# Reordering four ScalarE instructions per tile: exponential of z before the rounding, softplus before the shift

## What was changed

In ACT's loop the exponential of z (`exp_z`) comes ahead of the rounding of the next tile (`round_q`), and the softplus ahead of the shift. In the last steps the whole gate, too, then stands ahead of the rounding. No instruction is added, removed or altered, and no other engine's program changes.

```diff
             for c in range(C0, nt + LAG):
-                if c + F - 1 < nt:
-                    round_q(c + F - 1)
                 if LT - 1 <= c < nt:
                     gate(c - LAG)
                 if c < nt:
                     exp_z(c)
                 if c + F - 1 < nt:
+                    round_q(c + F - 1)
+                if c < nt:
+                    softplus(c)
+                if c + F - 1 < nt:
                     shift(c + F - 1)
                 if c + F + 3 < nt:
                     log_var(c + F + 3)
-                if c < nt:
-                    softplus(c)
                 if c < LT - 1:
                     gate_exp(c - LAG)
```

## The program it belongs to

```python
xn = layernorm(x)                                  # rows of 1024
# layer 1: because B and C don't depend on d, the sum over n is one number per row
B = xn @ W2 + b2;  C = xn @ W3 + b3                # 16 columns each
delta = softplus(xn @ W1 + b1)                     # z = xn @ W1 + b1
s = xn * delta * sum_n(B * C)
# layer 2: Hadamard rotation, 4-bit rounding per row, ternary weight
xh = xn @ H
scale = max(|xh|, per row) / 7
xq = clip(round(xh / scale), -8, 7) * scale
o = xq @ ternary(weight).T
out = x + s * silu(o)
```

## The kernel as it stood

| quantity | value |
|---|---|
| median time of 3 runs | 305.45 us |
| the profiled execution's own time | 306.31 us |
| its span, slowest core | 304.5 us (cores 302.6 to 304.5) |
| mean granted TensorE clock, per core | 0.974 to 0.988 |
| PE (TensorE matmuls) busy | 266.1 us, 87% |
| ACT (ScalarE) busy | 267.4 us, 88% |
| DVE (VectorE) busy | 261.3 us, 86% |
| POOL (GpSimd) busy | 146.2 us, 48% |
| chain that ended last, by engine | PE 72%, DMA 8%, DVE 7%, issue 6%, ACT 3%, POOL 3% |

### Profiler output for the unedited kernel

How to read it: one execution, slowest core, us unless ns; L and a number is a source line. 1 busy time by engine, 2 the same in 40 slices (tenths; PEclk the granted TensorE clock), 3 DMA queues, 4 the chain that set the end, 5 groups by cost and what they waited for, 6 DMA issues and landing times.

```text
span 304.5 us, 6525 instructions; the slowest of 8 cores (302.6 to 304.5 us)
## 1 busy us (share of the span) xinstructions
PE 266.1 (87%) x1715; PEld 135.0 (44%) x1715; DVE 261.3 (86%) x629; ACT 267.4 (88%) x327; POOL 146.2 (48%) x175
## 2 busy tenths in 40 slices
PE   0245759899999999999999999999999999999990
PEld 0135537444444444444444444444444444444440
DVE  2677989899999999999999999999999997777555
ACT  1498797799999999999999999999999999899983
POOL 8510001355555555555555555555666666533330
PEclk9999997999999999999999999999999999999996
DMA  6999885359798977989878999879997665633053
GB/s 145 271 256 207 239 244 178 71 137 202 205 184 222 171 235 206 210 207 199 219 207 123 266 150 286 195 166 231 160 216 220 88 190 81 187 115 103 2 173 138
DMA packets 73239, 55.60 MB, mean 183 GB/s; under 512 B 62579, under 2 KB 62835, under 8 KB 73204
## 3 DMA queue, kind: packets, MB, share of 16 engines
q1 hardware_dynamic: 70468, 47.79, 67.4%
q0 software_dynamic: 2736, 7.41, 10.0%
HBM read 25.37 MB, written 16.78 MB: 138 GB/s over the span
## 4 chain that ended last, share of the span: by engine, by line
PE 72%; DMA 8%; DVE 7%; issue 6%; ACT 3%; POOL 3%; DVEq 0%; ACTq 0%; POOLq 0%
PE psO L254 34%; PE psZ L239 31%; DMA W1c<-w 8%; PE psH L277 4%; PE psZ L267 3%; POOL W1c L771 1%; DVE st L547 1%; ACT lo L437 1%; ACT ez L423 1%; DVE tlt L680 1%; ACT eo L433 1%; POOL p L774 1%; DVE p L650 1%; DVE p L635 0%; DVE mx L591 0%
## 5 line engine op out<-in xcount | busy, mean ns | idle before, releaser
L254 PE MATMUL psO<-ternT,xqT 128*128 128x512 bf16 x512 | 120.5, 379 | 0.0
L239 PE MATMUL psZ<-W1c,xnT 128*128 128x512 bf16 x496 | 112.1, 379 | 0.0
L846 POOL TENSOR_TENSOR p<-xb,p 128x1024 f32<-128x1024 f32 x30 | 70.7, 2357 | 12.6 <-DVE p L635 12.5
L254 PEld LDWEIGHTS psO<-ternT,xqT 128*128 128x128 bf16 x512 | 47.7, 97 | 53.2
L239 PEld LDWEIGHTS psZ<-W1c,xnT 128*128 128x128 f16 x496 | 47.3, 98 | 51.7
L818 POOL TENSOR_SCALAR xn<-xb,rs,nm 128x1024 f16<-128x1024 f32 x28 | 33.5, 1195 | 50.1 <-DVE wq L581 50.0
L591 DVE TENSOR_REDUCE mx<-psH 128x1 f32<-128x1024 f32 x32 | 39.1, 1223 | 16.3 <-PE psH L277 16.3
L547 DVE BATCH_NORM_STATS2 st<-xb 128x6 f32<-128x512 f32 x64 | 40.8, 680 | 5.1 <-DMA xb<-x 5.1
L433 ACT ACTIVATE eo<-psO,nsa 128x1024 f32<-128x1024 f32 x31 | 34.5, 1114 | 8.4 <-PE psO L254 8.4
L635 DVE SCALAR_TENSOR_TENSOR p<-psO,ncc,qd 128x1024 f32<-128x1024 f32 x31 | 39.6, 1279 | 0.7 <-DVE qd L628 0.7
L410 ACT ACTIVATE xqm<-psH,c,ninv 128x1024 bf16<-128x1024 f32 x32 | 38.1, 1190 | 2.3 <-DVE ninv L599 2.3
(11 more groups left out here) (83 smaller groups left out, 285.3 us busy)
## 6 DMA issues: line engine op xcount, KB each, us to landing
out<-p SPq DMA_DIRECT2D x31, 512.0 KB, 4.5
xb<-x SPq DMA_DIRECT2D x30, 512.0 KB, 5.1
W1c<-w POOLq DMA_DIRECT2D x8, 256.0 KB, 21.2
p<-wf POOLq DMA_DIRECT2D x4, 512.0 KB, 15.0
xb<-x POOLq DMA_DIRECT2D x2, 512.0 KB, 10.8
wfx<-wf POOLq DMA_DIRECT2D x2, 512.0 KB, 28.1
eo<-wf POOLq DMA_DIRECT2D x1, 512.0 KB, 21.2
lo<-wf POOLq DMA_DIRECT2D x1, 512.0 KB, 26.9
```

The source lines that it names most:

```text
L239: last = pe.matmul(psZ[:, h * 512:(h + 1) * 512], xnT[t % NXT][:, ic * 128:(ic + 1) * 128], W1c[ic][:, h * 512:(h + 1) * 512], start=(ic = ...
L254: last = pe.matmul(o[:, h * 512:(h + 1) * 512], xqT[t % NQT][:, ic * 128:(ic + 1) * 128], ternT[:, ic * DM + h * 512:ic * DM + (h + 1) * 512],
L846: g.tensor_tensor(p[t % NP][:], xb[t % NX][:], p[t % NP][:], ALU.subtract).then_inc(gD, 1)
```

## Expected

The prediction took a loop through ACT's rounding to set the 7.80 us tile, with TensorE's own 7.55 us as the next period. About 28 tiles at 0.25 us give 7.0 us: 305.45 - 7.0 = 298.5 us, range 296.8 to 302.5.

## On the chip

The edit saved 2.7% of the run time.

The kernel takes 297.29 us (median of 4 runs) against 305.31 us for the kernel before, timed beside it. The ratio is 0.9725, 95% interval 0.9698 to 0.9753: 8.0 us faster. In one of the four runs, 321.85 us, two cores were granted a TensorE clock of 0.89 instead of 0.98 to 0.99, and runs of that kind are left out of every ratio here. The profiled execution took 296.53 us; its slowest core spans 295.0 us, against 304.5 us.

What follows compares the result with a forecast made beforehand.

Steps and rivals of the forecast that it cites:

- The loop: Output's second half, gate exponential, logarithm, gate, rounding, exponential of z, B/C, second half set the 7.80 us tile; rounding's 1.09 us leaves.
- What stops the gain: On TensorE, the stand of 0.25 us per tile goes and its own 7.55 us becomes the period.
- The exponential would start 3.7 us after z does: On ACT, the exponential waits for z alone (matmuls 184.61 to about 188.06), starting near 188.3 and ending near 189.3.
- ACT fits, barely: ACT, idle 0.26 us a tile, needs at most about 7.54 us, within TensorE's 7.55 us.
- The rival: later transposes hold TensorE up: Shift about 1.5 us later delays SyncE's transpose and queue; TensorE waits some 0.2 us a tile: about 311 us; slower 0.07.
- The size: Whole kernel: 7.0 us saved, from 305.45 to 298.5 us.
- about 28 tiles at 0.25 us: In the tile loop, TensorE's 0.25 us stand saved in about 28 tiles gives 7.0 us.
- head and tail keep their lengths: The stretches before and after the steady tiles were to stay as long as before.

## Review

### Why the prediction was right

The main cause of the 8.0 us: in the old order TensorE stood still for about 0.25 us in every tile, because the small B/C matmuls waited for ACT's exponential of z, and that stood behind the rounding in ACT's program. In the trace of before they start 0.14 or 0.15 us after that exponential's end in all 30 tiles of the loop; with the change they start 0.27 to 0.45 us after it. Two measurements show that this wait cost the time. With the change, the time from the output's first half to the B/C matmuls fell from 1.98 to 1.72 us and the tile from 7.80 to 7.55 us. With ACT's order left alone and the B/C matmuls placed 1.73 us later in TensorE's program, so that they found the exponential done, the tile took 7.55 us too and the kernel 297.77 us against 306.44 us, as much of a gain as the change gave. With the softplus alone moved, which leaves the rounding in front of the exponential, it took 306.24 us: no gain, which fits but is weaker evidence, because that order also costs ACT 0.25 us a tile.

Point by point:

- *The loop.* The forecast said that the period is set by a loop: output's second half, gate, rounding, exponential of z, B/C, second half. Right. From start to start the links are 1.20 us for the gate's first exponential, 1.21 for its logarithm, 0.96 for its last exponential, 1.09 for the rounding, 1.16 for the exponential of z, 0.20 for B/C and 1.98 for the second half with its release: 7.80 us, the period.
- *What stops the gain.* It said that of the 1.09 us taken out only 0.25 us would be seen, since TensorE's own 7.55 us then binds. Right: between 60 and 260 us TensorE shows 200.00 us busy of 200.00, and the tile took the same 7.55 us in three kernels with different orders on ACT or TensorE (the change, the B/C matmuls placed later, the logarithm in the softplus' place). Sixteen matmuls of 512 columns take 189.66 - 186.20 = 3.46 us, 0.216 us each. The Trainium skill (page "TensorE: Matmul & The Clock Gate", section "Wait — 56ns, not 53.3ns?") gives 215.7 ns from start to start at the 2.4 GHz level; the trace agrees.
- *The exponential would start 3.7 us after z does.* It starts 189.92 - 186.20 = 3.72 us after, released by z and no longer by the rounding.
- *ACT fits, barely.* Right for this order, but for a reason that the forecast didn't give. It read ACT's need, at most 7.54 us, off the old order's idle time and treated it as fixed. It depends on the order. With the exponential alone moved, rounding and shift become neighbours, the shift waits for the rounding's result, ACT's turn is 7.70 us and the kernel takes 302.0 us. With the softplus between them, ACT needs about 7.45 us (7.55 less the 0.11 us by which the exponential of z now waits for z: 1.07 us behind the gate's start, against 0.96 where ACT is the limit). So the second move of the change, worth nothing alone, is worth 0.15 us a tile on top of the first. It need not be the softplus: with the short logarithm of the variance in that place the kernel took 298.05 us. The forecast had no term for this; that the change moved the softplus as well was, as far as the forecast goes, luck, worth that 0.15 us a tile.
- *The rival: later transposes hold TensorE up.* It was to cost some 0.2 us a tile and didn't. The shift does come 1.5 us later in the tile (192.87 - 186.20 = 6.67 us after z's start, against 189.79 - 184.61 = 5.18), but in the steady stretch TensorE doesn't wait for it. In the last tile alone it waits for the transpose behind the shift. The shift in the timeline of before, and that wait in the timeline of after:

```profile
189.79 1.05 ACT L419 ACTIVATE xqb<-xqm 128x1024 bf16<-128x1024 bf16 x1
```

```profile
284.03 3.61 PE L254 MATMUL psO<-ternT,xqT 128*128 128x512 bf16 x16 [0.56 <-DMA xqT<-xqb]
```

- *The size: 7.0 us forecast, 8.0 measured.* The mis-sized term is "about 28 tiles at 0.25 us", with "head and tail keep their lengths". The first tile gave 1.17 us, not 0.25: in the old order its rounding waits for VectorE's first scale, and the exponential of z, although z was done, waited behind it. The rounding and the B/C matmuls show this in the timeline of before:

```profile
55.20 1.20 ACT L410 ACTIVATE xqm<-psH,c,ninv 128x1024 bf16<-128x1024 f32 x1 [2.33 <-DVE ninv L599]
...
57.47 0.35 PE L267 MATMUL psZ<-W23s,xnT 128*128 128x32 bf16 x8 [1.02 <-ACT ez L423]
```

The 27 tiles after it gave 7.24 us instead of 6.75. Twice ACT pauses 0.42 us ahead of the gate's last exponential in both kernels. Before, each pause went round the loop and lengthened its tile to 8.08 us; after, the loop has slack. One such pause in the timeline of before, then one in that of after, where TensorE keeps 216.41 - 208.86 = 7.55 us across it:

```profile
218.33 1.06 ACT L443 ACTIVATE sg<-lo 128x1024 f16<-128x1024 f32 x1 [0.42 <-ACT lo L437]
```

```profile
208.86 3.62 PE L239 MATMUL psZ<-W1c,xnT 128*128 128x512 bf16 x16
...
211.80 1.06 ACT L443 ACTIVATE sg<-lo 128x1024 f16<-128x1024 f32 x1 [0.42 <-ACT lo L437]
```

To the 1.17 and 7.24 us come 0.41 us gained between tiles 29 and 31 and 0.19 us lost behind them. These are four terms of one profiled pair, 8.6 us together; the medians differ by 8.0, so a single term holds to a few tenths at best.

### What to carry to other kernels

When an engine is 87% busy and yet seems to be the limit, compare, group by group, the time from one start to the next with what the matmuls in between need: a quarter microsecond repeated in every tile, nearly always too short to show as idle time, was here most of 8.0 us out of 305. Follow that wait round until it comes back to its start; if the sum of the links is the period, then whatever is queued inside the loop without belonging to it can go elsewhere, and the gain is the distance to the next limit (here 0.25 us), not the length of what was taken out (1.09 us). The next limit moves with the order too: where an engine has no slack, keep an instruction from standing right behind the one whose result it reads on the same engine, and put an independent one between.

### What the runs showed of the hardware that was not expected

Two large ACT instructions of which the second reads the first's output start 1.34 us apart, 0.14 us after the end of the first (1.20 us); if the second is independent they start 1.09 us apart, 0.11 us before that end. In this kernel the second of such a pair waits for a semaphore that the first sets; no run leaves that wait out, so what share of the time it has is open. The difference, 0.25 us, was the same for the softplus right behind its exponential (1.16 us with the softplus alone moved, against 0.91 us from the exponential to the rounding with the exponential alone moved). The Trainium skill (page "ScalarE: Activation LUTs", section "What ACT_TABLE_LOAD costs") says that ACTIVATEs back to back overlap by about 93 ns. The independent pairs agree, with 0.11 and 0.10 us; the dependent ones don't overlap.

Some ACT instructions that wait for the one before them start 0.42 us after its end instead of 0.14 us, twice in the steady stretch of the traces of before and after. What makes these pauses isn't shown. What they cost is: in the kernel before, where ACT lies on the loop, each lengthened its tile by 0.27 us; in the changed kernel, where TensorE is the limit, they cost nothing.
